# Softplus and its products made per unit, sixteen steps ahead, in a Mamba and tree kernel

### What does this kernel compute?

```python
h = concat([patch_embed(x) + pos, text_rows(x_txt)], axis=1)
def mamba_dir(xh, z, ...):
    xc = silu(causal_conv1d(xh, conv_w, conv_b))
    x_dbl = einsum('bld,ed->ble', xc, x_proj_w)             # dt_r (12), B (16), C (16)
    dt = softplus(einsum('blr,dr->bld', dt_r, dt_proj_w) + dt_proj_b)
    y = scan(h_t = exp(dt * A) * h_{t-1} + (dt * u) * B;  y_t = C . h_t) + u * Dskip
    return y * silu(z)
u = layer_norm(h); m = u + out_proj(forward + backward)
m = m + fc2(gelu(fc1(layer_norm(m))))
h = h + m;  h = h + fff_tree(layer_norm(h))
```

### What was edited?

Softplus is computed for one unit (384 columns) at a time in place of three units (1152 columns) at once: the projection `D` of unit U, its Exp, its Ln, four GpSimd operations and the transposes `U` stand 16 steps ahead of the unit's first scan, at the same offsets in every stretch of 8 steps. `dtu`, `one_e`, `log_e` and `dtuT` have two places, `dt` three, `xc` and `xdbl` two (one for each block). Conv, B and C of a block are made in steps 4 to 31 of the block ahead, the norm one block further ahead. After each Gelu and Silu the table set that holds both Exp and Ln is loaded by name. The loops run from block -1 to block 8, so the first block's preparation is the tables' block -1; the text rows of all sequences are masked before its conv.

```diff
-PRE_PE = {0: (Z0, 0), 1: (Z0, 1), 2: (Z1, 0), 3: (Z1, 1), 4: (UB[0], 0), 5: (X1[0], 0), 6: (UB[1], 0), 7: (X1[1], 0),
-          8: (H0, 0), 9: (H0, 1), 12: (UB[2], 0), 13: (H1, 0), 14: (H1, 1), 17: (Z2, 0), 18: (Z2, 1), 19: (H2, 0),
-          20: (H2, 1), 24: (XP, 0), 25: (XP, 1), 26: (XP, 2), 28: (DF[0], 0), 29: (DF[1], 0), 30: (DF[2], 0),
-          37: (UF[0], 0), 38: (DB[0], 0), 39: (UF[1], 0), 40: (DB[1], 0), 42: (UF[2], 0), 43: (DB[2], 0), 45: (Y1, 0),
-          46: (Y1, 1)}
-SILU_AT = 23
-SOFT_F_AT, SOFT_B_AT = 32, 45
-SOFT = (((0, 0),), ((0, 1), (1, 0)), ((0, 2),), ((0, 3), (1, 1)), ((1, 2),), ((1, 3), (2, 0)), ((2, 1),), ((2, 2),), ((2, 3),))
-POOL_F_AT, POOL_B_AT = 33, 46
-ROWS_AT, BIAS_AT, RESID_AT, GELU_AT, WALK_AT = 7, 8, 17, 22, (41, 42, 43)
+PRE = {      # name: (steps of TensorE's parts, step of the take)
+    "D2": ((0,), 1), "X1a": ((1,), 2), "X1b": ((2,), 3), "U1": ((3,), 4), "H0": ((4, 5), (6, 7)),
+    "D3": ((8,), 9), "U2": ((11,), 12), "H1": ((12, 13), (14, 15)),
+    "D4": ((16,), 17), "U3": ((19,), 20), "H2": ((20, 21), (22, 23)),
+    "D5": ((24,), 25), "U4": ((27,), 28), "XP": ((28, 29, 30), 31),
+    "D0": ((32,), 33), "U5": ((35,), 36), "Y0": ((36, 37), 38),
+    "D1": ((40,), 41), "U0": ((43,), 44), "Y1": ((45, 46), 47),
+}
+POST = {
+    "Z1": ((0, 1), 2), "BTB": ((2,), (3, 4)), "Y2": ((5, 5), 6), "Z2": ((6, 7), 8), "OUTP0": ((9, 10), 11),
...
+    "FFF_T0": ((32,), 33), "FFF_T1": ((33,), 34), "LOGITS": ((35,), 36), "BTF": ((38,), (39, 40)), "Z0": ((41, 42), 43),
+    "COEF_T": ((44,), 45), "FFF_OUT0": ((45,), 46), "FFF_OUT1": ((46,), 47),
+}
+EXP_AFTER, LN_AFTER, SOFT_AFTER = 2, 4, (5, 6, 7, 8)
+STATS_AT, POWER_AT, NORMALISE_AT = 36, 38, 39
+ROWS_AT, BIAS_AT, RESID_AT, GELU_AT, SILU_AT, WALK_AT = 7, 9, 18, 23, 24, (41, 42, 43)
...
+def softs(after):
+    out = {}
+    for j in range(UNITS):
+        q = PRE[f"D{j}"][0][0]
+        for i, a in enumerate(after):
+            run, at = divmod(q + a, PHASES)
+            out.setdefault(at, []).append((j, i, off(f"D{j}") - run))
+    return out
+
+EXPS, LNS, SOFTS = softs((EXP_AFTER,)), softs((LN_AFTER,)), softs(SOFT_AFTER)
...
-        dt = sb("dt", [128, 2, CH, COLS])
-        dtu = sb("dtu", [128, CH, COLS])
-        dtuT = sb("dtuT", [128, 2, PARTS, INNER])
+        dt = sb("dt", [128, 3, COLS])
+        dtu = sb("dtu", [128, 2, COLS])
+        dtuT = sb("dtuT", [128, 2, PARTS, 128])
...
-            def soft(kk, dr):
-                a(dtu[:, :, :], dtu[:, :, :], ACT.Exp, scale=-1.0).then_inc(S["soft_e"], 1)
-                a(one_e[:, :, :], dtu[:, :, :], ACT.Identity, bias=1.0).then_inc(S["soft_o"], 1)
-                a(gl[:, :, :], dtu[:, :, :], ACT.Ln, bias=1.0)
-                a(one_e[:, :, :], one_e[:, :, :], ACT.Identity, bias=-1.0).then_inc(S["soft_l"], 1)
+            def exp_tables():      # after each silu and after the Gelu of LOGITS
+                nc.scalar.preload_act_table_set("natural_log_exp_and_others")
+            def soft_exp(k, j):
+                U = UNITS * k + j
+                a(dtu[:, U % 2, :], dtu[:, U % 2, :], ACT.Exp, scale=-1.0).then_inc(S["soft_e"], 1)
+            def soft_log(k, j):
+                U = UNITS * k + j
+                w, e = one_e[:, U % 2, :], dtu[:, U % 2, :]
+                a(w, e, ACT.Identity, bias=1.0).then_inc(S["soft_o"], 1)
+                a(log_e[:, U % 2, :], e, ACT.Ln, bias=1.0)
+                a(w, w, ACT.Identity, bias=-1.0).then_inc(S["soft_l"], 1)
...
             stats(0)
-            for c in range(CH):
-                for i in range(CONVS):
-                    conv(0, c, i)
-            diagonals(0, 0, range(PARTS))
+            stats(1)
             dve.wait_ge(S["emb_hi"], 16 * (NSEQ - FIRST))
             mask_text(FIRST, NSEQ)
             dve.wait_ge(S["text_masked"], 2)
-            for Q in range(BLOCKS * PHASES):
+            for k in range(-1, BLOCKS + 1):
+                for q in range(PHASES):      # scan, conv, diagonals, gates and sums by the tables
```

More of the change, by code:

```diff
@@ L50 @@
[L50 to L58, removed]
@@ L65 @@
[L65 to L73, removed]
@@ new lines, with off, uses @@
+BY_DVE = ("H0", "H1", "H2", "BTB", "BTF", "Y0", "Y1", "Y2", "OUTP0", "OUTP1", "FC2_0", "FC2_1", "FFF_OUT0", "FFF_OUT1")
+def off(name):
+    return 1 if name in NEXT else -1 if name in BEFORE else 0
+def uses(table):
+    return [(k + off(n), n) for k in range(-1, BLOCKS + 1) for n in table if 0 <= k + off(n) < BLOCKS
+            and (0 <= k < BLOCKS or off(n))]
+PRE_USES, POST_USES = uses(PRE), uses(POST)
+PRE_COUNT, POST_COUNT = ({u: i for i, u in enumerate(us)} for us in (PRE_USES, POST_USES))
@@ new lines, in listed @@
+def listed(table, what):
+    out = {}
+    for n, use in table.items():
+        steps = use[what] if isinstance(use[what], tuple) else (use[what],)
+        for i, q in enumerate(steps):
+            out.setdefault(q, []).append((n, i))
+    return out
+PRE_PE, PRE_TAKE, POST_PE, POST_TAKE = listed(PRE, 0), listed(PRE, 1), listed(POST, 0), listed(POST, 1)
+CONV_OPS = ((0, 1, 2, 3), (4, 5, 6))
+CONVS = 7
+def softs(after):
+    out = {}
+    for j in range(UNITS):
[3 more added lines that the diff above has]
+            out.setdefault(at, []).append((j, i, off(f"D{j}") - run))
+    return out
@@ L204, in at_least, with bank_of, before, full @@
                 eng.wait_ge(S[name], value)
[L206 to L212, removed]
+        def bank_of(n):
+            return 6 if n in PRE else 7
+        def before(k, n):
+            return (PRE_COUNT if n in PRE else POST_COUNT)[(k, n)]
+        def full(k, n):
+            return ("pre_full" if n in PRE else "post_full", before(k, n) + 1 if k >= 0 else 0)
+        def free(k, n):
+            return ("pre_free" if n in PRE else "post_free", before(k, n) + 1 if k >= 0 else 0)
+        def is_free(n):
+            return S["pre_free" if n in PRE else "post_free"]
+        def there(k, n):
+            return (k + off(n), n) in (PRE_COUNT if n in PRE else POST_COUNT) and (0 <= k < BLOCKS or off(n) != 0)
         def tile(k, t):
@@ L280, in write_c @@
             def write_c(kk):
-                at_least(sp, "pre_free", pre_count(kk - 1, XP) + 1)
+                at_least(sp, *free(kk, "XP"))
                 for dr in range(2):
@@ L301, in store @@
             def store(kk):
-                at_least(sp, "post_free", post_count(kk + 1, FFF_OUT[1]) + 1)
+                at_least(sp, *free(kk, "FFF_OUT1"))
                 for b in range(PER):
@@ L415, in walk @@
                 if part == 0:
-                    at_least(pool, "post_free", post_count(kk + 1, LOGITS) + 1)
+                    at_least(pool, *free(kk, "LOGITS"))
                     s.done(g.tensor_scalar(go_r[:, 0, :, :], logit[:, :, :], 0.0, None, ALU.is_gt))
@@ L420, in walk @@
                     s.done(g.tensor_tensor(go_l[:, 1, :, :], go_l[:, 0, :, :], act_l[:, :, :], ALU.mult))
-                    at_least(pool, "post_full", post_count(kk, COEF_T) + 1 if kk else 0)
+                    at_least(pool, *full(kk - 1, "COEF_T"))
                     level(0, 1)
@@ L500, in _ @@
[L500 to L507, removed]
+            for k in range(-1, BLOCKS + 1):
+                for q in range(PHASES):
+                    if 0 < k * PHASES + q <= BLOCKS * PHASES:
+                        product(k * PHASES + q - 1)
+                    for j, step, ahead in SOFTS.get(q, ()):
+                        if 0 <= k + ahead < BLOCKS:
+                            soft(k + ahead, j, step)
+                    if q == POWER_AT and 0 < k + 2 < BLOCKS:
+                        ln_power(k + 2)
+                    if k > 0:
+                        if q == NORM0_AT[1]:
+                            post_power(k - 1, 0)
+                        if q == NORM1_AT[1]:
+                            post_power(k - 1, 1)
+                        if q == BIAS_AT:
+                            add_bias(k - 1)
+                        if q == RESID_AT:
+                            add_rows(k - 1)
+                        if q in WALK_AT:
+                            walk(k - 1, WALK_AT.index(q))
@@ new lines, in take @@
+            def take(k, n):
+                at_least(act, *full(k, n))
+                done = is_free(n)
+                if n in ("X1a", "X1b"):
+                    half = ("X1a", "X1b").index(n)
+                    at_least(act, "x1_zero", 1)
+                    a(padded(x1T[:, k % 2, half, :])[:, :, MARGIN:MARGIN + L],
+                      pre_bank[0:HALF, :].rearrange("p (b l) -> p b l", b=PER), ACT.Identity,
+                      scale=gains[:, 0, half:half + 1], bias=gains[:, 1, half:half + 1]).then_inc(done, 1)
+                elif n in ("Z0", "Z1", "Z2"):
+                    c = int(n[1])
+                    at_least(act, *free(k - 1, f"Y{c}"))
+                    a(gate[:, c, :], ps[:, bank_of(n), 0:COLS], ACT.Identity).then_inc(done, 1)
+                elif n == "XP":
```

(214 more changed lines are left out.)

337 lines of the change are left out of this document (76 added, 261 removed), and 2 rows, old and new, of the table POST.

### What does the profiler show before the change?

How to read it: one execution, slowest core, us unless ns; L and a number is a source line. 1 busy time by engine, 2 the same in 40 slices (tenths; PEclk the granted TensorE clock), 3 DMA queues, 4 the chain that set the end, 5 groups by cost and what they waited for, 6 DMA issues and landing times.

```text
span 1397.4 us, 24176 instructions
## 1 busy us (share of the span) xinstructions
PE 1126.7 (81%) x9544; PEld 624.4 (45%) x9544; DVE 906.0 (65%) x910; ACT 821.2 (59%) x1409; POOL 1005.0 (72%) x909
## 2 busy tenths in 40 slices
PE   2434988898889897898889897898889897899964
PEld 2212544454545454454545454454545454455523
DVE  6232886677566876677566876677566876587710
ACT  0046567746765577656765577656765577657421
POOL 0535878976689658986699668985699668987911
PEclk9655999999899998999899998999899998999975
DMA  6040020202011110202021110202021110202000
GB/s 195 12 123 3 1 92 2 91 2 91 3 68 33 51 43 10 91 1 91 2 69 33 53 41 12 89 1 91 2 69 32 56 38 13 89 11 82 1 9 9
DMA packets 32187, 63.02 MB, mean 45 GB/s; under 512 B 6429, under 2 KB 14730, under 8 KB 31946
## 3 DMA queue, kind: packets, MB, share of 16 engines
q1 hardware_dynamic: 30794, 59.89, 13.0%
q0 software_dynamic: 1280, 1.58, 0.8%
HBM read 58.71 MB, written 2.75 MB: 44 GB/s over the span
## 4 chain that ended last, share of the span: by engine, by line
PE 42%; POOL 21%; DVE 13%; ACT 13%; issue 10%; DMA 1%; SPq 0%; DVEq 0%; POOLq 0%; ACTq 0%
PE ps L814 11%; PE ps L828 10%; POOL hring L454 10%; DVE hring L1004 6%; PE ps L748 4%; PE ps L705 3%; ACT decay L598 3%; PE ps L780 3%; DVE xc L993 2%; PE ps L721 2%; POOL dt L382 2%; POOL gl L379 2%; DVE diagB L968 2%; PE ps L717 2%; POOL one_e L376 2%
## 5 line engine op out<-in xcount | busy, mean ns | idle before, releaser
L1004 DVE TENSOR_TENSOR_SCAN hring<-decay,ps 128x768 f32<-128x768 f32 x384 | 663.3, 1746 | 320.9 <-PE ps L814 283.1
L454 POOL TENSOR_TENSOR hring<-hring,crep 128x768 f32<-128x768 f32 x384 | 693.1, 1817 | 193.4 <-DVE hring L1004 191.6
L814 PE MATMUL ps<-diagB,dtuT 64*128 64x128 f32 x4608 | 390.0, 299 | 58.8 <-DVE hring L1004 58.7
L598 ACT ACTIVATE decay<-dt,a_neg 128x382 f32<-128x382 f32 x768 | 415.9, 607 | 32.0 <-DVE hring L1004 31.1
L814 PEld LDWEIGHTS ps<-diagB,dtuT 64*128 64x128 f32 x4608 | 313.4, 196 | 226.2 <-DVE hring L1004 117.1
L828 PE MATMUL ps<-hring,ident 64*64 64x384 f32 x3072 | 345.6, 522 | 5.0 <-ACT yhalf L612 4.7
L612 ACT ACTIVATE yhalf<-ps 128x384 f32<-128x384 f32 x96 | 41.8, 487 | 145.6 <-PE ps L828 145.6
L828 PEld LDWEIGHTS ps<-hring,ident 64*64 64x64 f32 x3072 | 84.1, 135 | 59.8 <-issue 13.2
L376 POOL TENSOR_TENSOR one_e<-one_e,dtu 128x384 f32<-128x384 f32 x48 | 47.9, 998 | 76.3 <-ACT one_e L587 76.3
L705 PE MATMUL ps<-yhalf,mask 128*64 128x384 f32 x192 | 76.1, 529 | 1.1 <-ACT yhalf L612 1.1
L1034 DVE TENSOR_TENSOR hh<-ps,hh 128x384 f32<-128x384 f32 (+1 forms) x48 | 21.8, 455 | 83.3 <-PE ps L748 45.4
(11 more groups left out here) (122 smaller groups left out, 1125.8 us busy)
## 6 DMA issues: line engine op xcount, KB each, us to landing
crep<-c_rows SPq DMA_DIRECT2D x128, 384.0 KB, 3.4
decay<-in_x_pad SPq DMA_DIRECT2D x2, 1024.0 KB, 7.4
crep<-in_patches SPq DMA_DIRECT2D x1, 2048.0 KB, 8.6
out<-hh SPq DMA_DIRECT2D x16, 96.0 KB, 2.5
c_rows<-xdbl SPq DMA_DIRECT2D x64, 6.0 KB
out<-hh SPq DMA_DIRECT2D x16, 48.0 KB, 2.5
w_in<-in_w_in SPq DMA_DIRECT2D x1, 576.0 KB
w_fc<-in_w_fc SPq DMA_DIRECT2D x2, 288.0 KB
```

What stands on the lines that cost most here:

```text
L454: g.tensor_tensor(h, h, crep[:, i, :], ALU.mult).then_inc(S["prodd"], 1)
L598: ins = a(dst[:, :, n, 0:L - 1], src, ACT.Exp, scale=a_neg[:, dr, c, 2 * i + n:2 * i + n + 1])
L814: ins = mm(bank[:, :, p, :], dtuT[rows, dr, p, c * 128:(c + 1) * 128], diagB[rows, dr, p, 2 * i * SPAN:(2 * i + 2) * SPAN], start=True, st ...
L1004: v.tensor_tensor_scan(hring[:, Q % HRING, :][:, way], decay[:, Q % DECAYS, dr:dr + PHASE][:, way], filled[:, way], 0.0, ALU.mult, ALU.add ...
```

### How long did it take before?

| | |
|---|---|
| Time, median of 3 | 1397.67 us (1397.41 to 1399.32) |
| Profiled execution, its own time | 1399.18 us |
| Its span | 1397.4 us |
| TensorE matmul busy | 1126.7 us (81%) |
| GpSimd busy | 1005.0 us (72%) |
| VectorE busy | 906.0 us (65%) |
| ScalarE busy | 821.2 us (59%) |
| Chain that ended last | PE 42%; POOL 21%; DVE 13%; ACT 13%; issue 10% |

### What was expected?

TensorE's list was taken as nearest to full, busy 135.7 of 157 us a block and losing some 21 us to waits in order. Sum: 1398 - 68 (blocks) + 18 (start) = 1348 us, range 1312 to 1388.

### Faster or slower?

Faster: a run takes 4.9% less time than it did.

The kernel after takes 1330.09 us (median of 4, 1326.11 to 1330.47) against 1397.54 us before (median of 4); the ratio is 0.951, with a 95% interval of 0.949 to 0.954. The forecast was 1348 us.

The account below looks back on a forecast made before the run.

Parts of the forecast that it names:

- less of the low clock: Granted clock 0.80 from 674 to 694 us, 0.93 over the block; counted within 8.5 us a block, no own size.
- The blocks: Steady state: waits of 10.5 us a block end, some come back; 8.5 us a block kept, 68 us in eight.
- the main term: Softplus of three units on ScalarE ahead of a copy TensorE needs: spread pieces end 6.2 us a block.
- The tree: Its coefficients wait behind softplus sums on GpSimd, 4.1 us a block; without that queue about half goes.
- Silu: Silu ahead of the B/C projection costs 2.3 us a block; four free steps between them should end it.
- The start: Before the steady state: three chunks of conv move behind masking, 21 us, softplus gives 3 back: plus 18 us.

### Why was the prediction right, and where it was not?

**The cause.** The gain is in the blocks, and it comes in the main from where softplus stands in ScalarE's in-order list and how long a piece it is. Before, three chunks were computed at once (1152 columns, 7.2 us with two table loads) a few steps before TensorE and GpSimd needed the outcome; after, one chunk at a time (384 columns) sixteen steps ahead. In the steps around the old piece (32 to 39) TensorE's idle time fell from 7 us to 0.1, its granted clock rose from 0.82 to 1.00, and they take 22.1 us in place of 27.9. With the new layout but without the one table set, and so with 138 table loads in place of 80, the kernel took 1344.1 us, so the layout alone gives 55 of the 67 us. The other direction agrees: 7.1 us of idle copies put at the old place of softplus, step 33, took the new kernel from 1330.1 to 1386.6 us, though ScalarE was idle a third of the time; 42 us of it fell in the blocks in which the old kernel had its softplus. The runs leave out two other candidates: with the four GpSimd operations of a unit lumped in one step the kernel took 1331.8 us, and with silu put back to one step ahead of its projection 1328.4 us. Two things aren't shown. Softplus of a whole direction put back into the new layout was not tried, so how the 55 us divide between the size of the piece and its lead is open. Nor was the other work that the layout moved tried by itself; steps 0 to 23, where most of it shows, became only 0.8 us shorter in sum.

**The clock.** The prediction counted on "less of the low clock" without a price of its own. TensorE runs the same 9544 matmuls in 1106.3 us in place of 1126.7, at a granted clock of 0.905 against 0.896. So of the 69 us between the spans 20 are busy time and 48 idle time.

**The table set** was not priced in the prediction at all. Alone in the old kernel it gave 31 us (1368.6 us); on top of the new layout it gives 14, and those at the start, the first blocks and the last one. The Trainium skill, page "ScalarE: Activation LUTs", section "Table sets: the hidden batching unit", names a set that holds both exp and ln, so that going from one to the other needs no further load; the traces agree, 80 loads became 49. The same page, section "What ACT_TABLE_LOAD costs", gives about 1283 ns for a load and a drain of about 1380 ns beside it. The load is 1283 ns in every row here. The drain isn't seen: in the old piece the +1 ends at 683.97 us, the load starts at 683.99, and Ln starts at 685.28. The measurement decides here, 1.3 us for a switch.

**The blocks, right in sum, in part by luck.** I forecast 8.5 us a block and 68 us in eight; from first to last scan it is 68.8 us. The direction, and the main term (TensorE waits behind the softplus piece), held: the wait of 6.2 us a block for the copy `pT` went. The sum is this close because misses cancel. Besides `pT` and silu (2.3 us), the waits for the copy `gate` and for the scan fell by 1.7 and 1.3 us a block, and TensorE's busy time by 1.3 in the block read; against that the wait for the tree rose by 1.7 us and the one for `yhalf` by 2.0. And the main term was read too literally. Cutting the piece around that very copy in the old kernel, on top of the table set, took the wait from 20.5 to 7.9 us in total and made the kernel 11 us slower: other waits took its place, and TensorE was busy 13.5 us longer for the same matmuls at a lower granted clock (0.899 against 0.911).

**The tree, wrong.** I let the wait for the tree's coefficients fall by half, from 4.1 us a block, because GpSimd would be free of queued sums. It rose to 5.8 us. The tree stands in the same three steps, and TensorE has less work of its own there to cover it (busy 20.8 us in steps 40 to 47 in place of 25.3); that this is the reason was not tested. It is now TensorE's longest wait in a block, with the clock at 0.83 around it. Spreading a unit's four GpSimd operations had no price either: lumped in one step they cost nothing (1331.8 us).

**Silu, wrong in the reading.** I counted the free steps between silu and projection as 2.3 us a block. Putting silu back one step ahead brought a wait of 3.2 us a block and no time, as a wait for `yhalf` went and the clock in those steps was 1.00 in place of 0.93. What the sum lacked, the falling waits for `gate` (13.6 us in all before, gone after) and for the scan (58.7 to 31.3 us), made up for silu and the tree.

**The start, mis-sized.** This is the term behind the 18 us between 1348 and 1330. I priced it at plus 18: 21 us of conv moved behind the masking of the text rows, 3 us back from a smaller softplus. It measured plus 1.8. Both halves were off, as the starts of the two timelines show. Before:

```profile
79.53 1.28 ACT L571 ACT_TABLE_LOAD   x1 [21.25 <-DVE xc L993]
...
131.51 3.40 DVE L1004 TENSOR_TENSOR_SCAN hring<-decay,ps 128x768 f32<-128x768 f32 x2 [36.89 <-ACT decay L598]
```

After:

```profile
88.12 2.84 DVE L933 TENSOR_SCALAR h<-h,flag 128x192 f32<-128x192 f32 x12 [34.27 <-DMA h<-in_emb,tok]
...
109.15 1.28 ACT L608 ACT_TABLE_LOAD   x1 [50.97 <-DVE xc L984]
...
129.10 0.90 PE L738 MATMUL ps<-ident,dtu 128*128 128x128 f32 x3 [3.00 <-ACT dtu L550]
...
133.31 3.40 DVE L995 TENSOR_TENSOR_SCAN hring<-decay,ps 128x768 f32<-128x768 f32 x2 [10.19 <-PE ps L817]
```

Silu of the first block starts 29.6 us later, not 21. The conv of three chunks behind the masking took 18.2 us (90.96 to 109.15). The other 11.4 us are a misread row: the old conv was not "nearly over" when the masking came at 91.8 us, it was over at 79.5. But from silu to the first scan it took 52.0 us before and takes 24.2 now, 27.8 us less and not 3. I compared the first transposes with the first transposes, and by these the start is indeed 20.1 us later (109.03 to 129.10). But the old kernel went on from there with the rest of the transposes and the whole softplus of the other direction before its first decay (the scan waited for ScalarE, 36.89 us), and the new one needs a single unit: from the first transposes to the first scan it took 22.5 us and takes 4.2.

### What carries over to other kernels?

In engines that run their lists in order, look for the long pieces with a near deadline, not only for the fullest engine: ScalarE was busy 65% of a block here, and a new order of it, with more table loads than before, gave 55 us. A wait row shows where a delay comes to light. Removing it can move it: with softplus cut in two around the copy a wait of 20.5 us fell to 7.9, and the kernel took 11 us more. Bringing one back can cost nothing: with silu one step ahead of its projection a wait of 22.6 us in all appeared, and the time stayed. So price a stretch by the time its steps take, and read the granted clock beside it, not the sum of its waits. For a start-up term compare times at the first instruction of the loop that sets the pace, since everything queued ahead of it counts.

### What was not expected of the hardware?

ScalarE took 89 more table loads of 1.28 us, 114 us in all, for 14 us of time, while 31 fewer loads in the old order gave 31 us: the same instruction cost 0.1 or 0.8 of its length by place. Steps 16 to 23 of the kernel after take 26.1 us in some blocks and 23.3 in others of the same execution. The difference is the granted clock. One block of each kind, from step 16 to step 24:

```profile
601.74:625.01 23.27, 22.22 (x200) 11.79 (x195) 17.32 (x16) 17.79 (x31) 19.54 (x14) 1.00 0.37 119
746.50:772.63 26.13, 25.25 (x203) 12.85 (x195) 17.54 (x17) 17.79 (x31) 19.65 (x14) 0.88 0.29 107
```

TensorE had waited 1.91 us for a scan just before in both. In the second the clock went to its lower level at 745.9 us and came back at 752.7. Why it fell in one and not in the other stays open, and it moves a block by 2.8 us, which is as much as some of the edits tried here.
